# A routed GLU layer in units of 256 rows, with gate and up computed transposed

### Which function is being tuned?

```python
# x: 32 x 256 x 128, fp32
def attn(x):                      # a recurrence over the 256 positions
    Bx = einsum('bsi,ni->bsn', x, B_w)
    state = tanh(exp(-min(A, 10)) * state + Bx[:, t])        # for each t
    return einsum('bsn,on->bso', h, Wo) + bo
def ffn(x):                       # 8192 rows, E=8 experts, I=512, the K=2 best of each row
    top_v, top_i = top_k(x @ gate_w.T, 2); probs = softmax(top_v)
    for each expert e:
        hidden = silu(x @ wg[e].T) * (x @ wu[e].T)           # 128 -> 512
        acc += combine[e][:, None] * (hidden @ wd[e].T)      # 512 -> 128
x = x + layernorm(attn(layernorm(x)))
x = x + layernorm(ffn(layernorm(x)))
```

### What was edited?

The expert layer works in units of 256 sorted rows, two adjacent rows in each partition: 72 units, of which 26 run in the rounds (two a round, from round 9 on) and 46 alone. Each unit is worked in two halves, each of 256 of the 512 hidden columns. For gate and up the weights are now the stationary operand, in blocks of 128 x 128, and the 256 transposed rows the moving one, so the product comes out transposed and goes to the down matmul as it is. The resident weights of gate and up are kept in fp32 once; ScalarE makes the high part and VectorE the low part of 512 weight columns for every half unit. The early rounds no longer make low parts of the weights.

```diff
     NTOK = NT * P
-    CAP = NTOK + P
-    MT = 2 * NTOK // P + E
-    XB, YB, PACK = 8, 4, 4
-    NH = 6
+    UR = 2 * P
+    CAP = NTOK + UR
+    MT = 2 * NTOK // UR + E
+    XB, YB, WB, PACK = 6, 2, 3, 4
...
-    R0, TPR = 8, 4
+    R0, UPR = 9, 2
     LAST = 6
-    COUNTED = (2, 4, 8, 10, NG)
-    FIRST_TILE = (0, 8, 24, 56, 72, MT)
+    COUNTED = (3, 4, 6, 10, NG)
+    FIRST = (0, 4, 8, 16, 32, MT)
...
-        W = sb("W", [P, 2 * E * IC * 2 * P], F32R)
+        W = sb("W", [P, E * IC * 2 * P])
+        w_hi, w_lo = sb("w_hi", [P, WB, 512], F32R), sb("w_lo", [P, WB, 512], F32R)
...
-        act_m, hid_m, hT = (sb(n, [P, 2, 512]) for n in ("act_m", "hid_m", "hT"))
-        xeT_hi, xeT_lo = sb("xeT_hi", [P, 2, P], F32R), sb("xeT_lo", [P, 2, P], F32R)
-        y_out = sb("y_out", [P, YB, D])
+        act_m, hidT = sb("act_m", [P, 2, 512]), sb("hidT", [P, 4, 512])
+        xeT_hi, xeT_lo = sb("xeT_hi", [P, 2, UR], F32R), sb("xeT_lo", [P, 2, UR], F32R)
+        y_out = sb("y_out", [P, YB, 2 * D])
...
+        def part_of(m, e):
+
+            return W[:, bass.ds(e * 2 * I + m % 2 * I, I)]
...
+            return UPR * (c - R0) + q // 2 if c >= R0 else None
...
+        FIRST_ALONE = UPR * (NG + LAST - R0)
+
+        def gate_bank(m):
+            return GATE if m <= 2 * FIRST_ALONE or m % 2 == 0 else GATE2
+
+        def up_bank(m):
+            return UP if m <= 2 * FIRST_ALONE or m % 2 == 0 else UP2
+
+        def x_bank(n):
+            return XT if n <= FIRST_ALONE else XT2
+
+        def y_bank(n):
+            return Y if n < FIRST_ALONE or (n - FIRST_ALONE) % 2 else XT
...
+                for a in range(2):
+                    last = pe.transpose(ps[:, x_bank(n), a * P:(a + 1) * P], xe[:, n % XB, a, 0:D], ident[:])
+                last.then_inc(xe_t, 1)
...
-            def glu(n, bank, first, done):
-                acc = tiles4(ps, bank)
-                hi, lo = parts(first + listed[n])
-                pe.matmul(acc, xeT_hi[:, n % 2, :], hi, start=True, stop=False)
-                pe.matmul(acc, xeT_hi[:, n % 2, :], lo, start=False, stop=False)
-                pe.matmul(acc, xeT_lo[:, n % 2, :], hi, start=False, stop=True).then_inc(done, 1)
-
-            def gate(n):
-                pe.wait_ge(xe_hi, n + 1)
-                pe.wait_ge(xe_lo, n + 1)
-                wait_for(pe, silu_ok, n if n <= FIRST_ALONE else n - 1)
-                if n >= FIRST_ALONE:
-                    wait_for(pe, hid_ok, n if n == FIRST_ALONE else n - 1)
-                glu(n, gate_bank(n), 0, g_mm)
...
-            def t_h(n):
-                pe.wait_ge(hid_ok, n + 1)
-                wait_for(pe, hT_ok, n)
-                if n < FIRST_ALONE:
-                    wait_for(pe, l2_xT, transposed["x"])
-                for k in range(IC):
-                    last = pe.transpose(ps[:, TH, k * P:(k + 1) * P], hid_m[:, n % 2, k * P:(k + 1) * P], ident[:])
-                last.then_inc(hT_t, 1)
-                transposed["h"] += 1
...
+            def glu(m, bank, which, done):
+                for k in range(IC // 2):
+                    acc = ps[:, bank, k * UR:(k + 1) * UR]
+                    cols = slice((2 * k + which) * P, (2 * k + which + 1) * P)
+                    hi, lo = w_hi[:, m % WB, cols], w_lo[:, m % WB, cols]
+                    pe.matmul(acc, hi, xeT_hi[:, m // 2 % 2, :], start=True, stop=False)
+                    pe.matmul(acc, hi, xeT_lo[:, m // 2 % 2, :], start=False, stop=False)
+                    last = pe.matmul(acc, lo, xeT_hi[:, m // 2 % 2, :], start=False, stop=True)
+                last.then_inc(done, 1)
+
+            def gate(m):
+
+                pe.wait_ge(part_hi, m + 1)
+                pe.wait_ge(part_lo, m + 1)
+                if m % 2 == 0:
+                    pe.wait_ge(xe_hi, m // 2 + 1)
+                    pe.wait_ge(xe_lo, m // 2 + 1)
+                if m <= 2 * FIRST_ALONE:
+                    wait_for(pe, silu_ok, m)
+                glu(m, gate_bank(m), 0, g_mm)
+
+            def up(m):
+                if m <= 2 * FIRST_ALONE:
+                    wait_for(pe, hid_ok, m)
+                glu(m, up_bank(m), 1, u_mm)
...
+            def down(n, a):
+
+                if a == 0:
+                    pe.wait_ge(hid_ok, 2 * n + 2)
+                    wait_for(pe, y_ok, n if n <= FIRST_ALONE else n - 1)
+                for i in range(IC):
+                    at = (2 * n + i // 2) % 4, (i % 2) * UR + a * P
+                    last = pe.matmul(ps[:, y_bank(n), a * D:(a + 1) * D], hidT[:, at[0], at[1]:at[1] + P],
+                                     Wd[:, bass.ds((listed[n] * IC + i) * D, D)],
+                                     start=i == 0, stop=i == IC - 1)
+                if a == 1:
+                    last.then_inc(y_mm, 1)
...
+            def alone(n):
+                if unit_exists(n):
+                    unit_starts(n)
+                    if n > FIRST_ALONE:
+                        pe.wait_ge(hid_ok, 2 * n - 1)
+                    if unit_exists(n + 1):
                         t_x(n + 1)
-                    if FIRST_ALONE <= n - 1 and tile_exists(n - 2):
-                        t_h(n - 2)
-                    if FIRST_ALONE <= n - 1 and tile_exists(n - 3):
-                        down(n - 3)
-                    if tile_exists(n):
-                        gate(n)
-                        up(n)
+                    gate(2 * n)
+                    up(2 * n)
+                    last_rows(n)
+                down(n - 1, 0)
+                if unit_exists(n):
+                    gate(2 * n + 1)
+                    up(2 * n + 1)
+                down(n - 1, 1)
...
-            def hT_copy(n):
-                if tile_exists(n):
-                    act.wait_ge(hT_t, n + 1)
-                    wait_for(act, y_mm, n - 1)
-                    act.copy(hT[:, n % 2, :], ps[:, TH, :]).then_inc(hT_ok, 1)
...
+                    wait_for(act, u_mm, m - WB + 1)
+                    act.copy(w_hi[:, m % WB, :], part_of(m, listed[n])).then_inc(part_hi, 1)
...
+            for n in range(FIRST_ALONE, MT):
                 xe_high(n + 1)
-                if n > FIRST_ALONE:
-                    hT_copy(n - 2)
+                part_high(2 * n + 1)
+                silu(2 * n)
+                part_high(2 * n + 2)
+                silu(2 * n + 1)
...
+            def hidden(m):
+                if unit_exists(m // 2):
+                    dve.wait_ge(silu_ok, m + 1)
+                    dve.wait_ge(u_mm, m + 1)
+                    wait_for(dve, y_mm, m // 2 - 1)
+                    dve.tensor_tensor(hidT[:, m % 4, :], act_m[:, m % 2, :], ps[:, up_bank(m), :], ALU.mult
+                                      ).then_inc(hid_ok, 1)
...
+                    dve.wait_ge(part_hi, m + 1)
+                    wait_for(dve, u_mm, m - WB + 1)
+                    dve.tensor_tensor(w_lo[:, m % WB, :], part_of(m, listed[n]), w_hi[:, m % WB, :].bitcast(F32),
+                                      ALU.subtract).then_inc(part_lo, 1)
...
+                    dve.tensor_tensor(y_out[:, n % YB, :].rearrange("p (a d) -> p a d", a=2),
+                                      ps[:, y_bank(n), 0:2 * D].rearrange("p (a d) -> p a d", a=2),
+                                      xe[:, n % XB, :, PROB:PROB + 1].broadcast_to([P, 2, D]), ALU.mult
+                                      ).then_inc(y_ok, 1)
...
                     n = turn_of(c, s // 4)
                     if n is not None:
-                        if n == 0 and part == 0:
+                        half = s // 4 % 2
+                        if n == 0 and half == 0 and part == 0:
                             xe_low(0)
-                        if part == 0:
-                            y_copy(n - 3)
-                        elif part == 2:
+                            part_low(0)
+                        if part == 0 and half == 0:
+                            y_copy(n - 2)
+                        elif part == 1:
+                            part_low(2 * n + half + 1)
+                        elif part == 2 and half == 0:
                             xe_low(n + 1)
                         elif part == 3:
-                            hidden(n)
+                            hidden(2 * n + half)
...
-                def low(j):
-
-                    n = 4 * (c - W0) + j
-                    if loads_weights(c) and n % 3 < 2:
-                        dve.wait_ge(w_hi_ok, n + 1)
-                        hi, lo = parts(n % 3 * E + n // 3)
-                        dve.tensor_tensor(lo, tiles4(ps, (1, 5)[n % 2]), hi.bitcast(F32), ALU.subtract
-                                          ).then_inc(w_lo_ok, 1)
...
+                y_copy(n - 2)
                 xe_low(n + 1)
-                y_copy(n - 3)
-                k = n - FIRST_ALONE
+                part_low(2 * n + 1)
                 if k == 0:
                     table_made(NF - 1)
-                for i in range(LPT * k, min(LPT * k + LPT, LASTS)):
```

(208 more changed lines are left out.)

145 lines of the change are left out of this document (64 added, 81 removed).

### What does the profiler show before the change?

How to read it: one execution, slowest core, us unless ns; L and a number is a source line. 1 busy time by engine, 2 the same in 40 slices (tenths; PEclk the granted TensorE clock), 3 DMA queues, 4 the chain that set the end, 5 groups by cost and what they waited for, 6 DMA issues and landing times.

```text
span 603.5 us, 15269 instructions
## 1 busy us (share of the span) xinstructions
PE 526.8 (87%) x3350; PEld 440.3 (73%) x3350; DVE 387.6 (64%) x1799; ACT 352.5 (58%) x1027; POOL 327.8 (54%) x342
## 2 busy tenths in 40 slices
PE   1486777688999999899999999999999999999980
PEld 1255665466777777777888888888888888888870
DVE  4698677857877777886655665444444567664643
ACT  3798776656766566665644444555545766565640
POOL 4243136745555545656655500677778787627753
PEclk9767776769999999999999999999999999999995
DMA  9514455591577507665766722333333324435314
GB/s 200 122 48 129 144 156 161 161 328 37 167 244 234 177 27 249 213 210 174 243 218 222 233 53 59 96 103 98 93 95 96 96 68 118 117 94 153 99 49 130
DMA packets 84038, 86.22 MB, mean 143 GB/s; under 512 B 10985, under 2 KB 58354, under 8 KB 83954
## 3 DMA queue, kind: packets, MB, share of 16 engines
q1 hardware_dynamic: 75762, 68.40, 37.8%
q0 software_dynamic: 8192, 16.86, 9.8%
HBM read 27.99 MB, written 57.22 MB: 141 GB/s over the span
## 4 chain that ended last, share of the span: by engine, by line
PE 55%; POOL 15%; issue 9%; DVE 9%; ACT 6%; SPq 1%; DMA 1%; POOLq 1%; DVEq 0%; ACTq 0%
PE ps L684 13%; PE ps L647 7%; PE ps L649 6%; POOL H L569 6%; PE ps L648 6%; PE ps L672 6%; PE ps L768 4%; POOL hid L569 3%; POOL tmp L569 3%; PE ps L765 2%; POOL H L577 2%; PE ps L624 2%; PE ps L635 2%; DVE drive L1166 2%; PE ps L792 2%
## 5 line engine op out<-in xcount | busy, mean ns | idle before, releaser
L540 POOL DMA_INDIRECT x_sorted<-xr,pos x128 | 125.4, 980 | 88.0 <-DVE pos L1223 53.6
L684 PE MATMUL ps<-Wd,hT 128*128 x1088 | 146.2, 277 | 6.4 <-DVE xeT_lo L1091 5.4
L1085 DVE TENSOR_TENSOR hid_m<-act_m,ps 128x512 f32<-128x512 f32 x136 | 93.5, 687 | 75.6 <-PE ps L649 51.0
L684 PEld LDWEIGHTS ps<-Wd,hT 128*128 128x128 f32 x1088 | 132.0, 191 | 9.6 <-issue 8.6
L647 PE MATMUL ps<-W,xeT_hi 128*128 x272 | 125.6, 462 | 5.9 <-issue 4.7
L882 ACT ACTIVATE act_m<-ps 128x512 f32<-128x512 f32 x136 | 81.4, 598 | 67.9 <-PE ps L649 66.1
L649 PE MATMUL ps<-W,xeT_lo 128*128 x272 | 108.1, 397 | 0.0
L648 PE MATMUL ps<-W,xeT_hi 128*128 x272 | 108.1, 397 | 0.0
L569 POOL DMA_INDIRECT H<-y_sorted,pos x64 | 61.3, 958 | 74.7 <-issue 69.7
L894 ACT COPY hT<-ps 128x512 f32<-128x512 f32 x136 | 79.8, 587 | 21.3 <-PE ps L672 20.5
L888 ACT CAST xeT_hi<-ps 128x128 fp32r<-128x128 f32 x136 | 36.0, 265 | 84.8 <-PE ps L635 84.3
(11 more groups left out here) (162 smaller groups left out, 754.8 us busy)
## 6 DMA issues: line engine op xcount, KB each, us to landing
y_sorted<-zero SPq DMA_DIRECT2D x66, 512.0 KB, 3.9
stage_in<-x_sorted SPq DMA_DIRECT2D x136, 64.5 KB, 1.9
y_sorted<-y_out SPq DMA_DIRECT2D x136, 64.0 KB
X<-in_L_attn_x_dram SPq DMA_DIRECT2D x16, 256.0 KB, 7.3
out_dram<-H SPq DMA_DIRECT2D x32, 128.0 KB
stage_in<-in_L_ffn_wg_dram SPq DMA_DIRECT2D x8, 256.0 KB, 4.2
stage_in<-in_L_ffn_wu_dram SPq DMA_DIRECT2D x8, 256.0 KB, 3.0
stage_in<-in_L_ffn_wd_dram SPq DMA_DIRECT2D x8, 256.0 KB, 2.9
```

The source lines that it names most:

```text
L540: pool.indirect_dma_start(out=x_sorted, out_offset=bass.IndirectOffsetOnAxis(ap=pos[:, w, GT * g + k:GT * g + k + 1], axis=0), in_=xr[:, g ...
L684: last = pe.matmul(ps[:, XY, Y:Y + D], hT[:, n % 2, k * P:(k + 1) * P], Wd[:, bass.ds((listed[n] * IC + k) * D, D)], start=k == 0, stop=k ...
L1085: dve.tensor_tensor(hid_m[:, n % 2, :], act_m[:, n % 2, :], ps[:, up_bank(n), :], ALU.mult).then_inc(hid_ok, 1)
```

### What were the times without the change?

| | before |
|---|---|
| median time | 606.14 us |
| the profiled execution's own time | 605.34 us |
| its span | 603.5 us |
| TensorE matmuls busy | 526.8 us (87%) |
| TensorE weight loads busy | 440.3 us (73%) |
| VectorE busy | 387.6 us (64%) |
| ScalarE busy | 352.5 us (58%) |
| GpSimd busy | 327.8 us (54%) |
| mean granted TensorE clock | 0.935 |

### What was predicted before the run?

TensorE was taken to bound the kernel from about 350 us. The part alone starting near 337 instead, matmuls end near 565 instead of 578; some 25 us of gathers and norms follow: 590 us, range 572 to 608.

### Faster or slower?

New time over old: 0.9586, so faster.

The kernel after takes 580.47 us (median of four runs, 579.56 to 584.98) against 606.16 us before beside it: ratio 0.9586, 95% interval 0.9536 to 0.9637. The profiled execution took 580.63 us, its span is 578.7 us. First its page: the busy times of the engines, and the shares of the chain of waits.

A forecast was written before the change was run, and what follows sets the result against it.

The forecast's parts named there:

- the transposes of the product that leave TensorE: On TensorE's path: the change removes four transposes of the product per tile, 0.44 us a tile.
- A unit alone, 4.9 us against 5.68 for two tiles: After the rounds: 24 x 0.12 + 16 x 0.111 + 0.25 for row transposes gives 4.9 us a unit.
- the forecast's way to slower: Each 256-column matmul waits for its weight load, 0.15 us; a unit takes 5.6 us, the kernel 622; chance of slower 0.18.
- Alone gives nothing: After the rounds: 46 units at 4.9 us against 80 tiles at 2.84, 227 us each, so no gain there.
- The earlier start of the part alone, 13 us: Work after the rounds starts at about 337 us instead of 350; the gain is this earlier start.
- Early rounds without low parts, and round 8 without tiles: Early rounds lose the weights' low parts and one round has no tiles any more: perhaps 8 us saved together.
- Rounds 16 to 21: The rounds without recurrence, before the part alone: they lose about 10 us of TensorE time.
- A few us: Beside the recurrence: VectorE's new 512-wide subtraction, perhaps 0.6 us, four times a round, may eat a few us.
- TensorE bounds the kernel: From about 350 us, where 80 tiles alone began, TensorE is the bound, one tile every 2.84 us.
- some 25 us: After the matmuls: the end of gathers and norms stays some 25 us, perhaps more as larger units finish last groups later.

### Why was the prediction right, and where its steps were not?

**The outcome.** The forecast was faster, 590 us in a range of 572 to 608, and 580.47 was measured against 606.16 before. The main cause is the one given, the transposes of the product that leave TensorE: put back into the kernel after as idle work, they cost 38.6 us of span (617.3 against 578.7), 7.6 of them in rounds 16 to 21, 28.1 in the part alone and 2.7 at the end. Without that saving the change would have lost: with them put back it took 619.81 us, and the kernel before took 606.02 beside it. By stages, all of the gain lies where it was forecast, ahead of the part alone, which began 24.9 us earlier and then took about as long as before.

**What the change pays and saves besides.** Putting the early subtractions for the weights' low parts back cost 7.9 us (588.37). Cutting VectorE's new subtraction, which makes the low part of the weights for each half unit, from 512 to 128 columns in the rounds saved 12.9 (567.60). The larger units are an estimate: 68 units up to the last needed one are 136 tiles' work against 132, two units of 4.86 us or 9.7. Together -38.6 - 7.9 + 12.9 + 9.7 = -23.9, against -24.8 in the spans; the sum treats these as independent, which was not tested, and holds no price for the new subtractions in the part alone or for the quarter of them left in the rounds. That it comes so close shows little.

**A unit alone, 4.9 us against 5.68 for two tiles.** Right: 4.86, and 256-column matmuls every 0.119 us where 0.12 was forecast. The weight load hides behind them. So the forecast's way to slower, in which each matmul waits for its weight load and costs 0.15 us (622 us in all), did not come. The Trainium skill, page "TensorE: Matmul & The Clock Gate", section "Back-to-back issue gap", gives N/2.4 + 2.5 ns for an isolated matmul of N columns at the full clock; by that formula 256 columns are about 109 ns, an estimate. The trace, at a granted clock of 1.00, is near it with 119 ns, a little above.

**"Alone gives nothing."** Right in sum (222.6 us before, 220.1 after), but by another count, and by luck. The prediction set 80 tiles against 46 units, 227 us for each (46 x 4.9 is 225), and took the chain's last TensorE entry at 578 us for the end of the matmuls. That entry was tile 131; four tiles that no gather waited for followed, to 587 us. What counts ends at tile 131 or unit 67: 76 tiles at a mean of 2.93 us, 42 units at a mean of 5.24. At the steady steps, 76 x 2.84 and 42 x 4.86, the part alone would have gained 11.7 us. It lost nine of these again, for which the prediction had no term: the first units and some of the last are slower than the rest, and TensorE idles 7.8 us in that stage.

**The earlier start of the part alone, 13 us.** This is the term that was mis-sized: it was 24.9 us (first silu alone at 355.4 before, 330.4 after). Early rounds without low parts, and round 8 without tiles, were put at 8 us together and gave 15.9. Rounds 16 to 21 were put at 10 and gave 13.6. Put back into the kernel after, the transposes cost only 7.6 us there, and with three of the four left out of the kernel before these rounds came down by 0.5 us (87.6 against 88.1). So the transposes alone do not explain the 13.6, and what does was not isolated; the change also gives the rows' transposes, the results and the routing other banks of PSUM and drops waits that tied them.

**"A few us" for the new subtraction beside the recurrence.** Right in sign: rounds 9 to 15 lost 4.5 us. The subtraction took 0.69 us there, 0.6 was forecast. But the prediction named TensorE, busy 28.64 of 30 us, as the full engine there, and its work did not set the pace: with three of the four transposes left out of the kernel before, these rounds took 125.9 us against 124.4, and with all put back into the kernel after 129.1 against 128.9. In the kernel after VectorE's work did: the subtraction cut to a quarter gave 10.2 us back. Nor did the lower granted clock lengthen these rounds (0.91 in the mean after, 1.00 before): with the transposes put back it was 0.94, for more work in the same time. A saving on TensorE and a cost on VectorE do not add up where VectorE's order sets the pace.

**"TensorE bounds the kernel" from 350 us on.** This step failed in what it left out. TensorE was busy 226 of 227 us there, but between 385 and 490 us GpSimd's gathers were just as late as the tiles, and the chain of waits showed them. With three of the four transposes left out of the kernel before, a tile took 2.51 us instead of 2.84, and the kernel still 601.76 us: VectorE waited 10.4 us for GpSimd at the first finishing of the output, with the tiles' work behind that wait. With the finishing moved to later tiles as well it took 586.07 us; moved alone, 604.34. The change moves both: its first gather starts 28.7 us earlier (351.66 against 380.34), and its tail has new turns. Its chain from 343.66 to 565.43 us holds no GpSimd work among its long pieces. That it kept its gain for these reasons is argued from this; neither was taken back alone.

**The end, put at "some 25 us".** It took 28.2 us after the last needed unit, 25.5 before. Four units that no gather waits for still run then, in the same order of VectorE as the last norm: the last gather was issued by 564.62 us, and the last power waited for statistics that VectorE took after its copy of the last unit at 567.51.

### What carries over to other kernels?

Time that one engine saves is kept only if every other chain that meets it in a fixed program order moves too: look along the whole chain of waits for stretches where another engine takes over, and move the turns tied to it in the same change. When work passes from a full engine to another, price it in the stage where that other engine's order of work may set the pace (here VectorE beside the recurrence, busy 23 of 30 us before), not over the whole span. And check which instance the last entry of the chain is before lengths are counted back from it.

### What did the runs show of the hardware that was not expected?

A VectorE subtraction of two operands in SBUF is held while GpSimd adds two tiles in SBUF. The timeline of the kernel after:

```profile
417.98 1.29 POOL L589 TENSOR_TENSOR H<-H,hid 128x512 f32<-128x512 f32 x1
...
418.36 1.47 DVE L1139 TENSOR_TENSOR w_lo<-W,w_hi 128x512 fp32r<-128x512 f32 x1 [0.21 <-ACT w_hi L922]
...
420.35 0.68 DVE L1139 TENSOR_TENSOR w_lo<-W,w_hi 128x512 fp32r<-128x512 f32 x1
```

The same subtraction takes 0.67 to 0.69 us when GpSimd only issues gathers, and 1.47 here: it ends 0.56 us after the add. Ten of those alone took 1.37 to 2.39 us, each beside an add of GpSimd. All ten ended 0.55 to 0.56 us after the add, also the longest, which had begun 0.54 us before it. Beside a power of GpSimd alone, which reads up to 8 columns of two tiles in SBUF, the subtraction kept its 0.68 to 0.69 us, fourteen times. The product, with one input in PSUM, kept its 0.68 to 0.69 us beside the adds too. The ten cost VectorE 9.2 us, and several lie on the chain of waits. How long TensorE waited for the subtraction in the part alone (us in total, times, longest):

```profile
PE ps L661 <- DVE w_lo L1139: 5.7, 6, 1.7
```

Five of these six waits are behind a subtraction beside an add, 0.38 us behind the one shown. The Trainium skill, page "SBUF — State Buffer", section "SBUF: two separate sides", says that VectorE and GpSimd share a pair of ports as an exclusive lock, taken also by a VectorE instruction with two inputs in SBUF against a GpSimd instruction that reads SBUF. For the adds the trace agrees, with 1.47 against 0.68 us; beside the powers no lock shows. So the new subtraction costs more than its length, and that the product has the same length says nothing of it.
